# Attention and a routed expert layer on eight cores: the value mixing moved ahead of the transposes, the exponents ahead of the turned copies

## The chip, the cores and the metric

The kernel runs on all 8 cores of one Trainium2 chip. Each core computes one of eight independent inputs with the same program, and the cores exchange nothing. The metric is device time in microseconds (us) of the slowest core. All times of instructions are microseconds from the start of the span of the profiled core.

## What is computed

For each of the eight inputs x (512 tokens of 128 values) the kernel computes one transformer layer:

```python
x = x + attention(layernorm(x))     # 16 heads of 64, one shared key/value head, rotary positions, causal
x = x + experts(layernorm(x))       # top 2 of 8 low-rank experts on a common gated FFN of 512

q = rope(x @ Wq) * 64 ** -0.5       # 16 heads
k, v = rope(x @ Wk), x @ Wv         # one head
attn = softmax(where(causal, -max, q @ k.T))
out = (attn @ v) @ Wo
```

The change lies in the attention part alone.

## The kernel before

Each engine has its own list of instructions, written out by hand, and starts them strictly in that order; an instruction that waits for a semaphore holds back all that stands behind it on its engine. SyncE (SP) issues DMAs.

**Rounds and steps.** The 16 heads are 8 pairs, and two pairs make a couple. The tokens are two halves of 2 tiles of 128. A *round* r (0 to 7) is one half of the tokens times one couple of pairs: rounds 0 to 3 are the first half of the tokens, rounds 4 to 7 the second. A round has 4 *steps*, one tile of tokens and one pair of heads each; step n = 4r + s. The first and second step (s = 0, 1) are the first tile, the third and fourth (s = 2, 3) the second. In the second half of the tokens a row of scores has 384 values (first two steps) or 512 (last two). "Round 5, step 3" below is the third step of round 5.

**What a step does, engine by engine.**
- TensorE: `score` (L1035) makes the scores of both heads of step n in PSUM. `turn_probs` (L1054) transposes the exponents of step n - 2 on TensorE into PSUM. In steps 3 and 4 `mix_values` (L1066) multiplies the turned exponents of round r - 1 with v: pair 0 in step 3, pair 1 in step 4.
- VectorE: `row_max` (L525) reads the scores, adds the mask, writes them to SBUF (`probs`) and leaves the negative row maximum in `neg_max`.
- ScalarE: `exponents` (L849) turns `probs` into exponents with their row sums; `copy_turned` (L859) copies what `turn_probs` left in PSUM to SBUF (`probs_T`).

**Once in a round.** TensorE projects the next round's queries in step 1 (`project_queries`, L995); VectorE multiplies them with the rotary tables (`scale_queries`, L463), GpSimd (POOL) adds the halves (`rotate`, L308); in step 3 TensorE transposes them (`transpose_queries`, L1021), ScalarE copies the high parts (`high_queries`, L837: L840 and L841) and VectorE subtracts them to get the low parts (`split_queries`, L488: L492 and L494), each behind its copy. The low parts must stand before the next round's scores.

**The inverses of the row sums.** VectorE takes reciprocals step by step and, in the next round's step 1, transposes them (`flip_inverse`, L546). SP writes them to DRAM (L270) and reads them back broadcast (L275, `inv_wide`). In step 1 of the round after, `scale_heads` (L558) multiplies the mixed values with them, at the head of VectorE's list for that step; TensorE then applies Wo (`project_heads`, L1084, step 2) and VectorE adds to x (`add_to_x`, step 2).

**Waits that matter here.** In rounds 0 to 3 the turned exponents have two PSUM buffers; from round 4 on they fill both banks, and `turn_probs` of a step needs `copy_turned` of the step before it:

```python
wait_reuse(pe, probs_T_ready, m - 1 if r < COUPLES else m)      # L1059, in turn_probs(m)
```

`mix_values` of pair 0 needs `copy_turned` up to the third step of the round before, pair 1 all four (L1073); pair 0 also needs `add_to_x` of two rounds before (L1071). `split_queries` stands on VectorE behind `row_max` of step 3 and ahead of `row_max` of step 4.

**Extra work.** In round 5 VectorE takes the statistics of the first half's new x behind `split_queries` (step 3), and normalises behind `row_max` (step 4), ahead of `scale_heads` of round 6. Round 7 projects no queries; its steps hold the experts' first pieces, among them `turn_masks` (L1135), which TensorE does at the end of step 4, ahead of the last turned exponents.

Of the kernel before, what the change touches and what calls it, by code (L numbers as in the profile page):

```python
# [39 lines left out]
ROUNDS = HALVES * COUPLES  # L40
# [49 lines left out]
def layer(nc, x_dram, wkv_dram, wq_dram, wo_dram, gate_dram, down_drams, rope_dram, inv_dram, out_dram):  # L90
    with ExitStack() as ctx:
# [712 lines left out]
        def _(act):  # L804
# [54 lines left out]
            def copy_turned(m):  # L859

                r, s, l, p, i = step_of(m)
                if s == 0:
                    wait_reuse(act, heads_in_psum, r - 1)
                act.wait_ge(probs_turned, m + 1)
                nc.scalar.activation(  # L865
                    probs_T[r % 2][:, 2 * p:2 * p + 2, 0:i + 1, l * P:(l + 1) * P],
                    turned(m).rearrange("p h (j q) -> p h j q", q=P), ACT.Copy) \
                    .then_inc(probs_T_ready, 1)
# [64 lines left out]
            for n in range(STEPS):  # L933
                r, s, l, p, i = step_of(n)
                if n == 3:
                    high_keys(1)
                if n == 2 or (s == 2 and 1 <= r < ROUNDS - 1):
                    high_queries(r + 1)
                if s >= 2:
                    copy_turned(n - 2)  # L940
                exponents(n)
                if s < 2 and n >= 2:
                    copy_turned(n - 2)

                if r == COUPLES + 2 and s == 3:
                    copy_normalised(0)
                if r == COUPLES + 3 and s == 0:
                    copy_logits(0)
                if r == COUPLES + 3 and s == 2:
                    share_ratio(0)  # L950
                    high_ranks(0)
                if r == COUPLES + 3 and s == 3:
                    copy_masks(0)
# [34 lines left out]
        def _(pe):  # L988
# [249 lines left out]
            for n in range(STEPS):  # L1238
                r, s, l, p, i = step_of(n)
# [15 lines left out]
                    project_queries(r + 1)  # L1255
                if s == 1 and r >= 2:
                    project_heads(r - 2)
                if s == 2 and 1 <= r < ROUNDS - 1:
                    transpose_queries(r + 1)
                if r == COUPLES + 3 and s == 2:  # L1260
                    rank_inputs(0)
                if n >= 2:
                    turn_probs(n - 2)
                if n == ROUND_STEPS + 2:
                    pe.wait_ge(wo_loaded, 16)

# [3 lines left out]
                    mix_values(r - 1, 0)  # L1270
                if s == 3 and r >= 1:
                    mix_values(r - 1, 1)

                if r == COUPLES + 2 and s == 3:
                    turn_normalised(0)
# [120 lines left out]
```

## Time and profile before

| | |
|---|---|
| median of 3 runs | 140.2 us (139.78 to 140.51) |
| the profiled execution | 139.45 us |
| its span, slowest core (core 5) | 137.4 us; the other cores 135.3 to 137.4 |
| granted TensorE clock, mean by core | 0.987 to 1.000 of 2.4 GHz; core 5: 1.000 |
| busy share of the span | TensorE matmul 89%, TensorE weight load 76%, VectorE 70%, ScalarE 64%, GpSimd 28% |
| chain that ended last, by engine | TensorE 58%, DMA 13%, ScalarE 8%, VectorE 8% |

A busy share is a mean over the whole span. The stages differ: rounds 1 to 3 last some 8.6 us each, round 5 12.4 us; the experts' part follows from about 95 us on. In the chain, the DMA share lies in rounds 1 to 4, and TensorE holds most of it from 51 us on. In the lines below, "idle before <-releaser" at the end of a line gives how long the engine stood idle just before that instruction, and what ended the idle time. PE is TensorE's matmul, PEld its weight load, DVE VectorE, ACT ScalarE.

### The profile page before, as it was taken

The page shows a single profiled execution, that of the slowest core. Times are in us where ns is not written, and L with a number is a line of the kernel's source. Part 1 is how long each engine was busy: PE and PEld are TensorE (multiplying, and loading weights), DVE is VectorE, ACT ScalarE, POOL GpSimd, SP SyncE. Part 2 cuts the span into 40 slices and gives each one's busy share as a digit, 9 for nine tenths or more (in the row PEclk, how much of TensorE's full clock was granted, in tenths as well). Part 3 has the DMA queues.
Part 4 walks back from the last instruction along what each step waited for, and adds up shares of the span by engine and source line. Part 5 has one row for each costly group of instructions (what it writes and reads, how often), then busy time and mean ns, then how long its engine had stood idle before and what let it go on. Part 6 is the DMA issues. An engine that isn't in the chain of part 4 may idle for free.

```text
span 137.4 us, 2802 instructions; the slowest of 8 cores (135.3 to 137.4 us)
## 1 busy us (share of the span) xinstructions
PE 122.9 (89%) x896; PEld 104.6 (76%) x896; DVE 95.9 (70%) x357; ACT 88.2 (64%) x240; POOL 38.0 (28%) x64
## 2 busy tenths in 40 slices
PE   5855766996979979999999999999999999999991
PEld 5744755695776957896798788779799998999880
DVE  0778799576796796969896668865246997369423
ACT  3215998876868789999769789689514761088010
POOL 5117903206035072072219900000632000720000
PEclk9999999999999999999999999999999999999999
DMA  4799500200202002002002000200200000000101
GB/s 90 189 260 266 200 0 6 71 8 8 69 1 78 3 4 76 5 1 76 2 1 65 19 0 1 79 5 1 67 9 5 0 0 0 0 0 5 38 2 41
DMA packets 9343, 6.02 MB, mean 44 GB/s; under 512 B 1264, under 2 KB 8432, under 8 KB 9328
## 3 DMA queue, kind: packets, MB, share of 16 engines
q1 hardware_dynamic: 8768, 5.45, 14.1%
q10 hardware_dynamic: 560, 0.39, 1.2%
q8 instruction: 7, 0.11, 0.3%
q14 instruction: 8, 0.07, 0.2%
HBM read 5.54 MB, written 0.29 MB: 42 GB/s over the span
## 4 chain that ended last, share of the span: by engine, by line
PE 58%; DMA 13%; ACT 8%; DVE 8%; issue 5%; SPq 4%; POOL 1%; DVEq 0%; ACTq 0%; POOLq 0%
PE psum L1078 11%; PE psum L1062 9%; DMA inv_wide<-inverses 8%; PE psum L1119 7%; PE psum L1120 7%; PE psum L1121 7%; PE psum L1048 5%; ACT probs L856 4%; PE psum L1050 4%; DMA inverses<-inv_turned 3%; PE psum L1088 3%; SPq L270 2%; DMA x<-in_x 2%; DVE probs L534 2%; ACT probs_T L865 2%
## 5 line engine op out<-in xcount | busy, mean ns | idle before, releaser
L856 ACT ACTIVATE probs<-probs,neg_max 128x128 f32<-128x128 f32 (+3 forms) x64 | 35.2, 556 | 7.7 <-DVE neg_max L534 7.5
L534 DVE CUSTOM_DVE_ANT_0 probs<-psum,mask 128x128 f32<-128x128 f32 (+3 forms) x64 | 28.7, 486 | 8.0 <-PE psum L1050 7.8
L1048 PE MATMUL psum<-k_hi,q_split 128*128 128x256 f32 (+2 forms) x64 | 22.8, 368 | 2.7 <-DVE q_split L485 1.4
L865 ACT ACTIVATE probs_T<-psum 128x256 f32<-128x256 f32 (+3 forms) x32 | 22.2, 694 | 4.2 <-PE psum L1062 4.0
L1062 PE MATMUL psum<-ident,probs 128*128 128x128 f32 x160 | 22.8, 273 | 0.4 <-ACT probs_T L865 0.3
L1078 PE MATMUL psum<-probs_T,v 128*64 128x256 f32 (+1 forms) x192 | 20.6, 352 | 0.0
L1062 PEld LDWEIGHTS psum<-ident,probs 128*128 128x128 f32 x160 | 18.6, 141 | 2.3 <-issue 1.1
L1050 PE MATMUL psum<-k_lo,q_split 128*128 128x256 f32 (+2 forms) x64 | 19.9, 323 | 0.0
L1078 PEld LDWEIGHTS psum<-probs_T,v 128*64 128x64 f32 x192 | 12.4, 136 | 7.1 <-issue 2.0
L1048 PEld LDWEIGHTS psum<-k_hi,q_split 128*128 128x128 f32 x64 | 12.0, 188 | 5.5 <-issue 3.7
L314 POOL TENSOR_TENSOR q_rot<-q_cos,q_sin 128x256 f32<-128x256 f32 x6 | 4.4, 730 | 36.3 <-DVE q_sin L475 36.3
L1050 PEld LDWEIGHTS psum<-k_lo,q_split 128*128 128x128 f32 x64 | 12.1, 189 | 0.4
L856 ACT ACTIVATION_READ_ACCUMULATOR probs<-probs,neg_max 128x1 f32 x64 | 12.3, 191 | 0.0
L379 POOL TENSOR_TENSOR zm_hi<-mask_T,z_hi 128x256 fp32r<-128x256 f32 x4 | 2.9, 733 | 30.8 <-DVE zm_lo L653 30.8
L566 DVE TENSOR_TENSOR heads_T<-psum,inv_wide 128x512 f32<-128x512 f32 x8 | 5.5, 691 | 7.5 <-DMA inv_wide<-inverses 5.9
L902 ACT ACTIVATE gated<-psum 128x256 f32<-128x256 f32 x16 | 6.0, 385 | 7.0 <-PE psum L1121 6.7
L1030 PE MATMUL psum<-ident,q_rot 128*128 128x128 f32 x32 | 5.1, 283 | 4.8 <-POOL q_rot L315 4.3
L661 DVE TENSOR_TENSOR hidden<-gated,psum 128x256 f32<-128x256 f32 x16 | 6.6, 418 | 3.2 <-ACT gated L902 3.2
L1030 PEld LDWEIGHTS psum<-ident,q_rot 128*128 128x128 f32 x32 | 3.5, 140 | 6.6 <-POOL q_rot L315 5.7
L1088 PE MATMUL psum<-wo,heads_T 128*128 128x128 f32 x64 | 8.4, 274 | 0.0
L999 PE MATMUL psum<-wq,xnT 128*128 128x256 f32 x32 | 8.2, 379 | 0.0
L1088 PEld LDWEIGHTS psum<-wo,heads_T 128*128 128x128 f32 x64 | 8.0, 191 | 0.0
(166 smaller groups left out, 265.8 us busy)
## 6 DMA issues: line engine op xcount, KB each, us to landing
inv_wide<-inverses SPq DMA_DIRECT2D x16, 128.0 KB, 3.1
wo<-in_wo SPq DMA_DIRECT2D x1, 512.0 KB, 9.2
inverses<-inv_turned SPq DMA_DIRECT2D x32, 1.0 KB
wq<-in_wq SPq DMA_DIRECT2D x1, 256.0 KB, 6.4
w_gate<-in_w_gate SPq DMA_DIRECT2D x1, 256.0 KB, 8.3
w_up<-in_w_up SPq DMA_DIRECT2D x1, 256.0 KB, 7.2
b_gate<-in_b_gate SPq DMA_DIRECT2D x1, 256.0 KB, 7.4
b_up<-in_b_up SPq DMA_DIRECT2D x1, 256.0 KB, 6.9
```

What stands on the lines that cost most here:

```text
L534: nc.vector.tensor_tensor_reduce(out=probs[s][:, h, 0:(i + 1) * P], in0=scores(n)[:, h, 0:(i + 1) * P], in1=mask[:, S - (i + 1) * P:], sca ...
L856: nc.scalar.activation(at, at, ACT.Exp, bias=neg_max[:, s, h:h + 1], scale=-1.0, accum_out=row_sum[:, s, h:h + 1]).then_inc(exp_done, 1)
L865: nc.scalar.activation(probs_T[r % 2][:, 2 * p:2 * p + 2, 0:i + 1, l * P:(l + 1) * P], turned(m).rearrange("p h (j q) -> p h j q", q=P), A ...
L1030: last = nc.tensor.transpose(out, q_rot[:, 2 * s:2 * s + 2, :].rearrange("p h d -> p (h d)"), ident[:, :])
L1048: nc.tensor.matmul(out, q, k_hi[:, 0:seen_keys(i)], start=h == 0 or not together, stop=False, skip_group_check=True)
L1050: last = nc.tensor.matmul(out, q, k_lo[:, 0:seen_keys(i)], start=False, stop=h == 1 or not together, skip_group_check=True)
L1062: last = nc.tensor.transpose(turned(m)[:, h, j * P:(j + 1) * P], probs[s][:, h, j * P:(j + 1) * P], ident[:, :])
L1078: last = nc.tensor.matmul(mixed[h * DH:(h + 1) * DH, p * HS + lo:(p + 1) * HS], v[:, j, :], probs_T[r % 2][:, 2 * p + h, j, lo:HS], start= ...
L1088: last = nc.tensor.matmul(mixed[:, l * P:(l + 1) * P], heads_T[:, (p * HT + l) * P:(p * HT + l + 1) * P], wo[:, 2 * (r % COUPLES) + p, :], ...
L1119: nc.tensor.matmul(out, w_hi[n][:, at], hi, start=start, stop=False, **more)
L1120: nc.tensor.matmul(out, w_hi[n][:, at], lo, start=False, stop=False, **more)
L1121: return nc.tensor.matmul(out, w_lo[n][:, at], hi, start=False, stop=stop, **more)
```

## The change

Only the two hand-written lists of ScalarE and TensorE are touched, in their loops over the steps. No instruction is added or removed, and VectorE's, GpSimd's and SP's lists stay as they are.

```diff
 # ScalarE, for step n
                 if n == 3:
                     high_keys(1)
-                if n == 2 or (s == 2 and 1 <= r < ROUNDS - 1):
+                if n == 2:
                     high_queries(r + 1)
-                if s >= 2:
-                    copy_turned(n - 2)
                 exponents(n)
-                if s < 2 and n >= 2:
+                if s == 2 and 1 <= r < ROUNDS - 1:
+                    high_queries(r + 1)
+                if n >= 2:
                     copy_turned(n - 2)
```

```diff
 # TensorE, for step n, behind score(n)
-                if s == 2 and 1 <= r < ROUNDS - 1:
-                    transpose_queries(r + 1)
                 if r == COUPLES + 3 and s == 2:
                     rank_inputs(0)
-                if n >= 2:
-                    turn_probs(n - 2)
...
                 if s == 2 and r >= 1:
                     mix_values(r - 1, 0)
                 if s == 3 and r >= 1:
                     mix_values(r - 1, 1)
+                if s == 2 and 1 <= r < ROUNDS - 1:
+                    transpose_queries(r + 1)
+                if n >= 2:
+                    turn_probs(n - 2)
```

TensorE's list in round 5, from the third step's last score matmul to the fourth step's first, before (L1030 transposes the queries, L1062 the exponents, L1078 mixes; `probs0` is the buffer of the round's first step, `probs_T0` the turned exponents of round 4):

```order
L1050 MATMUL psum<-k_lo,q_split1 128x512
L1030 MATMUL psum<-ident,q_rot 128x128 x4
L1062 MATMUL psum<-ident,probs0 128x128 x6
L1078 MATMUL psum<-probs_T0,v 64x256 x6
L1078 MATMUL psum<-probs_T0,v 64x128 x2
L1048 MATMUL psum<-k_hi,q_split1 128x512
```

The same place now:

```order
L1050 MATMUL psum<-k_lo,q_split1 128x512
L1078 MATMUL psum<-probs_T0,v 64x256 x6
L1078 MATMUL psum<-probs_T0,v 64x128 x2
L1030 MATMUL psum<-ident,q_rot 128x128 x4
L1062 MATMUL psum<-ident,probs0 128x128 x6
L1048 MATMUL psum<-k_hi,q_split1 128x512
```

The mixing has moved ahead of the transposes of queries and exponents; the trace shows each of these eight matmuls as two records, hence its x16.

ScalarE's list over round 5's steps 2 to 4, before (L856 exponents, 384 wide in step 2 and 512 wide in steps 3 and 4; L840 and L841 the queries' high parts; L865 the turned copies):

```order
L856 ACTIVATE probs1,row_sum<-probs1,neg_max 128x384 x2
L865 ACTIVATE probs_T0<-psum 128x8x128
L840 ACTIVATE q_split0<-psum 64x512
L841 ACTIVATE q_split0<-psum 64x512
L865 ACTIVATE probs_T1<-psum 128x2x3x128
L856 ACTIVATE probs2,row_sum<-probs2,neg_max 128x512 x2
L865 ACTIVATE probs_T1<-psum 128x2x3x128
L856 ACTIVATE probs3,row_sum<-probs3,neg_max 128x512 x2
```

And now:

```order
L856 ACTIVATE probs1,row_sum<-probs1,neg_max 128x384 x2
L865 ACTIVATE probs_T0<-psum 128x8x128
L856 ACTIVATE probs2,row_sum<-probs2,neg_max 128x512 x2
L840 ACTIVATE q_split0<-psum 64x512
L841 ACTIVATE q_split0<-psum 64x512
L865 ACTIVATE probs_T1<-psum 128x2x3x128
L856 ACTIVATE probs3,row_sum<-probs3,neg_max 128x512 x2
L865 ACTIVATE probs_T1<-psum 128x2x3x128
```

The exponents of steps 3 and 4 have moved up, ahead of the queries' copies and of the turned copy of their step.

TensorE at the end of round 7, from the fourth step's last score matmul on, before (L1144 turns the masks, the second L1062 row is behind the loop):

```order
L1050 MATMUL psum<-k_lo,q_split1 128x512
L1062 MATMUL psum<-ident,probs1 128x128 x6
L1078 MATMUL psum<-probs_T0,v 64x256 x6
L1078 MATMUL psum<-probs_T0,v 64x128 x2
L1144 MATMUL psum<-ident,mask_wide 128x128 x4
L1062 MATMUL psum<-ident,probs2 128x128 x8
```

And now:

```order
L1050 MATMUL psum<-k_lo,q_split1 128x512
L1078 MATMUL psum<-probs_T0,v 64x256 x6
L1078 MATMUL psum<-probs_T0,v 64x128 x2
L1062 MATMUL psum<-ident,probs1 128x128 x6
L1144 MATMUL psum<-ident,mask_wide 128x128 x4
L1062 MATMUL psum<-ident,probs2 128x128 x8
```

Between the transposes of `probs1` and those of `probs2` only the masks are left.

## Rows read from the trace of the kernel before

**Rows 1.** Windows of core 5: start:end, us, busy us (count) PE, PEld, DVE, ACT, POOL, clock, DMA, GB/s

```profile
57.70:70.10 12.40, 12.40 (x95) 10.09 (x94) 10.62 (x39) 10.08 (x23) 3.97 (x5) 1.00 0.08 22
...
94.00:101.00 7.00, 7.00 (x67) 5.80 (x65) 2.41 (x8) 3.69 (x5) 3.49 (x5) 1.00 0.13 38
```

**Rows 2.** Timeline, round 3 into 4: start, us, engine, line, [idle before <-releaser]

```profile
42.18 0.59 ACT L840 ACTIVATE q_split<-psum 64x512 fp32r<-64x512 f32 x1 [0.58 <-PE psum L1030]
...
43.69 0.50 ACT L856 ACTIVATE probs<-probs,neg_max 128x256 f32<-128x256 f32 x1
...
45.76 0.69 DVE L566 TENSOR_TENSOR heads_T<-psum,inv_wide 128x512 f32<-128x512 f32 x1 [0.68 <-DMA inv_wide<-inverses]
```

**Rows 3.** Timeline, end of round 0, ScalarE and VectorE

```profile
19.64 0.38 ACT L865 ACTIVATE probs_T<-psum 128x256 f32<-128x256 f32 x1
...
21.02 0.17 DVE L544 RECIPROCAL row_inv<-row_sum 128x2 f32<-128x2 f32 x1 [0.20 <-ACT probs L856]
```

**Rows 4.** Timeline, TensorE, round 4 step 3 and round 5 step 1

```profile
50.47 0.66 PE L1030 MATMUL psum<-ident,q_rot 128*128 128x128 f32 x4 [0.45 <-POOL q_rot L315]
...
51.41 0.85 PE L1062 MATMUL psum<-ident,probs 128*128 128x128 f32 x6 [0.29 <-ACT probs_T L865]
...
57.25 1.04 PE L1062 MATMUL psum<-ident,probs 128*128 128x128 f32 x8
```

**Rows 5.** Timeline, ScalarE and VectorE, round 4 steps 2 to 4

```profile
50.69 0.57 ACT L865 ACTIVATE probs_T<-psum 128x512 f32<-128x512 f32 x1
...
51.17 0.58 ACT L840 ACTIVATE q_split<-psum 64x512 fp32r<-64x512 f32 x1
...
51.78 0.68 DVE L492 TENSOR_TENSOR q_split<-psum,q_split 64x512 fp32r<-64x512 f32 x1 [0.23 <-ACT q_split L840]
...
53.09 0.71 ACT L856 ACTIVATE probs<-probs,neg_max 128x512 f32<-128x512 f32 x1
...
54.23 0.69 DVE L534 CUSTOM_DVE_ANT_0 probs<-psum,mask 128x512 f32<-128x512 f32 x1 [1.06 <-PE psum L1050]
...
54.88 0.81 ACT L865 ACTIVATE probs_T<-psum 128x768 f32<-128x768 f32 x1 [0.28 <-PE psum L1062]
```

**Rows 6.** Timeline, TensorE, rounds 5 to 7

```profile
61.51 0.60 PE L1030 MATMUL psum<-ident,q_rot 128*128 128x128 f32 x4
62.07 0.85 PE L1062 MATMUL psum<-ident,probs 128*128 128x128 f32 x6
62.85 1.73 PE L1078 MATMUL psum<-probs_T,v 128*64 128x256 f32 x16
...
72.08 1.04 PE L1062 MATMUL psum<-ident,probs 128*128 128x128 f32 x8
...
73.88 0.60 PE L1030 MATMUL psum<-ident,q_rot 128*128 128x128 f32 x4
...
81.30 1.03 PE L1062 MATMUL psum<-ident,probs 128*128 128x128 f32 x8
```

**Rows 7.** Timeline, VectorE and ScalarE, round 5 step 3 to round 6 step 1

```profile
62.14 0.59 ACT L840 ACTIVATE q_split<-psum 64x512 fp32r<-64x512 f32 x1 [0.22 <-PE psum L1030]
...
63.13 0.68 DVE L492 TENSOR_TENSOR q_split<-psum,q_split 64x512 fp32r<-64x512 f32 x1
...
65.75 0.69 DVE L534 CUSTOM_DVE_ANT_0 probs<-psum,mask 128x512 f32<-128x512 f32 x1 [0.22 <-PE psum L1050]
...
68.96 0.56 DVE L534 CUSTOM_DVE_ANT_0 probs<-psum,mask 128x384 f32<-128x384 f32 x1
...
69.62 0.62 ACT L856 ACTIVATE probs<-probs,neg_max 128x384 f32<-128x384 f32 x1 [1.00 <-DVE neg_max L534]
...
70.84 1.00 ACT L865 ACTIVATE probs_T<-psum 128x1024 f32<-128x1024 f32 x1
```

**Rows 8.** Timeline, ScalarE and TensorE, end of round 7

```profile
91.36 0.81 ACT L865 ACTIVATE probs_T<-psum 128x768 f32<-128x768 f32 x1 [0.55 <-PE psum L1062]
...
93.42 1.04 PE L1062 MATMUL psum<-ident,probs 128*128 128x128 f32 x8
```

## The prediction

> **What bounds the kernel now.** I read the page first, then the chain that ended last, then the timelines of TensorE, ScalarE and VectorE side by side, round by round. They show three regimes.
>
> Rounds 1 to 3 hang on the trip of the inverses through DRAM. At the head of step 1 VectorE stands idle for `inv_wide` (0.68 us before round 4's `scale_heads`) and only then takes the row maxima and sends the next inverses off [rows 2]. What the other engines do in these rounds costs nothing as long as VectorE gets there before the data.
>
> From round 5 on TensorE's list sets the pace: 12.40 us busy in a stretch of 12.40 [rows 1]. Step follows step with one small wait, between the query transposes and the transposes of exponents (61.51 to 62.07, 0.56 us; four transposes last 0.60 with their tail and eight 1.04, so that each adds 0.11 and four need 0.44) [rows 6].
>
> Round 4 lies between. TensorE waits 0.45 us for GpSimd's rotated queries and 0.29 us for a turned copy [rows 4], and ScalarE and VectorE run a chain nearly as long as TensorE's list.
>
> **What the change moves.** Counts stay equal, so it can only shift waits. Three things happen in step 3. The mixing, whose inputs are two steps old, fills TensorE's waits for queries and copies. The query transposes, and with them `high_queries`, `split_queries` and, behind these, step 4's `row_max`, come later by the length of a mixing (1.73 us with its tail [rows 6]; I take 1.75). And each turned copy now stands behind the exponents of its step. From round 4 on the next transposes need that copy, so a path grows that did not exist: exponents, query copies, splits, row maxima, exponents, copy, transposes. I follow it through each round; what counts is whether the copy lands before TensorE arrives.
>
> **End of round 0: 0.15 us gained.** The copy at 19.64 [rows 3] moves behind step 4's exponents, on whose sums VectorE waits 0.20 us for the first flip of the inverses (21.02). At most these 0.20 us are won, at least nothing; I take 0.15, since the row maximum ahead of those exponents soon binds. The inverses' trip hands this on to rounds 1 to 4.
>
> **Rounds 1 to 3: nothing.** Exponents of 256 (0.50 us each, two of them [rows 2]) now precede `high_queries`. Of this 1 us ScalarE had 0.58 idle waiting for TensorE; so the splits come 0.4 us later, under the 0.68 us for which VectorE waits at 45.76. If that cover were gone, each excess would be paid in three rounds. TensorE's earlier mixing buys nothing here.
>
> **Round 4: 0.5 us lost.** ScalarE's copy of step 2 starts at 50.69; the next instruction can go at 51.17 [rows 5]. It is now the pair of step 3's exponents, 2 x 0.71 = 1.4 us, and `high_queries` starts at 52.58. The low parts follow 0.61 behind (51.17 to 51.78), two at 0.69 each: 53.19 to 54.57. Step 4's row maximum thus starts at 54.57 instead of 54.23: the 1.06 us that VectorE waited for scores is used up and 0.34 more. Its exponents can start 0.78 later (0.69 and the 0.08 of the readout), at 55.35, and take 1.4: 56.76. Only then comes the turned copy of 768, 0.81 us, and TensorE starts 0.15 us behind a copy's end (50.69 + 0.57 to 51.41 [rows 4, 5]): 57.72. Before, these transposes started at 57.25 [rows 4]. What TensorE saved (0.45 and 0.29) is spent waiting here, and 0.47 on top.
>
> **Round 5: 1.1 us more.** All starts 0.47 late. The query transposes were at 61.51 [rows 6], now 61.51 + 0.47 + 1.75 = 63.73. `high_queries` follows 0.63 behind (61.51 to 62.14), the first split 0.61 behind that: 64.97, where it was 63.13 [rows 7]. From there to round 6's first row maximum VectorE has splits, statistics, row maximum, normalising and `scale_heads`: 63.13 to 68.96, 5.83 us, of which only 0.22 is waiting (at 65.75). So the row maximum comes at 64.97 + 5.61 = 70.58, 1.62 late. Its exponents start 0.66 behind and take 1.22 (68.96, 69.62, 70.84), then the copy of 1024, 1.00, and 0.15: step 2's transposes at 73.61 instead of 72.08 [rows 6], 1.53 late. Of this 1.06 is new.
>
> **Round 6: 0.1 us more.** The query transposes go at 73.88 + 1.53 + 1.75 = 77.16. The same chain without the normalising: 0.63 + 0.61 + 1.38 + 0.78 + 1.4 + 0.96 = 5.76 us to round 7's first transposes, 82.92. TensorE gets there at 81.30 + 1.53 = 82.83 [rows 6], as round 7 projects no queries.
>
> **Round 7: 0.65 us more.** At the end of step 4 the transposes stood ahead of the mixing, which hid their copy (91.36 [rows 8]). Now they stand behind it, 1.75 later, and only the masks lie between them and the next transposes. The copy starts at 91.36 + 1.75 = 93.11, ends 0.81 later, and 0.15 behind it TensorE goes on: 94.07 instead of 93.42. The exponents of step 4 are done by then.
>
> **Entering and leaving the mixing: nothing, 0.3 us either way.** The mixing's 64-column form costs a gap at both ends. Behind transposes it is 0.12 us (0.78 from 62.07 to 62.85, less six times 0.11 [rows 6]). Behind scores the trace has no such place; the nearest row is this one, and a longer last matmul can only add. Leaving into transposes in place of scores may give it back. With 0.04 us for each of eight mixings I keep 0.3 for the range.
>
> **The sum.** -0.15 + 0.47 + 1.06 + 0.1 + 0.65 = +2.1 us. Behind round 7 TensorE's list runs without a break (7.00 busy of 7.00 [rows 1]), so nothing gives it back. Against the profiled execution's 139.45 us this is 141.55. The median of the runs is 0.75 above that execution, so **142.3 us** is predicted, 1.5% slower. About 0.5%, 0.7 us, can be told from no change.
>
> How much room TensorE has decides whether late copies are paid. By its matmuls it has 0.1 us in round 5 [rows 1, 6]. The Trainium skill ("Trainium Kernel Development and Optimization", Performance Expectations) holds matmul busy time for a bad measure of distance to the limit and takes the weight loads' busy share; by that share, 10.09 of 12.40 us, 2.3 us a round would be free and the late copies of rounds 4 to 7 would vanish in them, which leaves the 0.15 gained. I side with the rows: the starts of matmuls follow one another with no gap that a wait could fill.
>
> **Rivals.**
> 1. *Faster: the waits go and every copy is in time.* TensorE's 0.45 and 0.29 us in round 4, 0.12 each in rounds 5 and 6 and the 0.15 of round 0 make 1.1: 139.1 us. It decides at step 1 of rounds 5 and 6: the copies must land 0.5 and 1.5 us sooner than I work out. For it: VectorE idles 1.06 us at 54.23. Against it: from 63.13 to 68.96 it idles 0.22. Chance 0.09.
> 2. *No change: TensorE absorbs the late copies.* Only round 0's gain and some of round 7's loss remain: 139.9 to 140.7 us. It needs slack in TensorE's list that its matmul rows deny. Chance 0.14.
> 3. *Slower still: the inverses' trip breaks too.* If the splits of rounds 1 to 3 come later than the 0.68 us of cover, as when `high_queries` must wait for the transposes behind the mixing as well, `scale_heads` and each later flip slip. With 0.3 us of excess in three rounds: 143.2 us. Against it: the mixings there are half as long. Chance 0.12.
> 4. *The clock falls.* At the end of round 7 transposes, masks, a wait and transposes follow without a mixing between. In the trace the granted clock is 1.00 in both stretches of [rows 1], the level of 2.4 GHz. At 1.2 GHz the 7.00 us of rows 1 would take up to 7 more: 149 us at the worst. Against it: the masks stand beside transposes before as well, at 93 us, and the stretch behind them kept the clock. Chance 0.02.
>
> That the change doesn't do what it says is excluded: both lists are written by hand, and the moved rows stand in them.
>
> **How the numbers follow.** The forecast has 0.63. Its terms reach from: round 0, 0 to 0.2 gained; round 4, from 0 (TensorE's saved 0.74 covers it) to 0.6; round 5, 0.6 to 1.5; round 6, 0 to 0.3; round 7, 0.5 to 0.9; the gaps, 0.3 either way. Taken together, not all at one end, that is 141.1 to 143.4. The range goes down to 140.3 to take in the upper half of rival 2, and to 143.5 to hold rival 3's likely price. Rival 1 and most of rival 2 that falls below, with rival 4, are what is left out. Faster by over 0.5%: 0.10 (rival 1 and a little). Within 0.5%: 0.15. Slower: 0.75.
>
> **What would show it.** Right: in round 4 no idle on TensorE before the query transposes, but some 0.5 us before the transposes of round 5's step 1, released by ScalarE's L865; some 1.1 us in all before those of round 6's steps 1 and 2; 0.6 us before the last but one L1062 of round 7; VectorE never idle before step 4's row maximum; `high_queries` starting behind L856. Round 5 to 6 takes 13.4 us from L1030 to L1030 instead of 12.4. Wrong: TensorE idle nowhere in rounds 5 to 7, `inv_wide` arriving at a VectorE that is still busy in rounds 2 to 4, or a clock under 1.00 from 90 us on.

## The result, and the profile after

| | before | after |
|---|---|---|
| median of the runs compared | 139.99 us (4 runs) | 142.42 us (141.78 to 142.62, 4 runs) |
| ratio, with its 95% interval | | 1.0173 [1.0134, 1.0212] |
| the profiled execution, its span | 139.45, 137.4 us (core 5) | 142.39, 140.4 us (core 6) |
| chain that ended last | TensorE 58%, DMA 13%, ScalarE 8%, VectorE 8% | TensorE 47%, VectorE 18%, ScalarE 17%, DMA 8% |

The change costs 2.4 us. Where they arise is best seen core by core. The cores reach round 4 over 2 us apart (45.4 to 47.5 us before, 45.5 to 48.1 now), but the flip of the inverses on VectorE (L550, once in a round, in step 1) is a mark that they share. From the flip in round 4 to the end of a core's span there were 89.9 us before (89.9 to 90.0 over the eight cores), and 92.2 now (on all eight). Up to that flip the eight cores took 46.72 us on average before and 46.79 now. So the loss lies in the second half of the tokens, on every core alike.

The page of the changed kernel, granted clock in 40 slices and the chain that ended last by engine:

```profile
PEclk9999999999999999999999999999999999999999
PE 47%; DVE 18%; ACT 17%; DMA 8%; issue 5%; SPq 2%; ACTq 0%; DVEq 0%
```

The clock stayed where it was. Less of the chain lies on TensorE (47% in place of 58%), more on VectorE and ScalarE (18% and 17% in place of 8% each). The table of waits says where (us in total, times, longest):

```profile
DVE q_split L492 <- ACT q_split L840: 9.0, 6, 1.8
...
PE psum L1062 <- ACT probs_T L865: 3.0, 6, 0.6
```

Before, the first of these was 4.3 us and the second a single wait of 0.3 us. The 4.3 us for which TensorE waited for the rotated queries (L1030 behind GpSimd's L315), nearly all of them in rounds 1 to 3, have fallen to one wait of 0.5 us. On the other cores all three sums move the same way. TensorE's timeline of core 6, rounds 4 to 7:

```profile
50.93 0.87 PE L1078 MATMUL psum<-probs_T,v 128*64 128x256 f32 x8 [0.46 <-DVE x L555]
...
55.37 0.84 PE L1062 MATMUL psum<-ident,probs 128*128 128x128 f32 x6 [0.59 <-ACT probs_T L865]
...
58.38 1.06 PE L1062 MATMUL psum<-ident,probs 128*128 128x128 f32 x8 [0.58 <-ACT probs_T L865]
...
64.44 0.66 PE L1030 MATMUL psum<-ident,q_rot 128*128 128x128 f32 x4
...
71.34 1.06 PE L1062 MATMUL psum<-ident,probs 128*128 128x128 f32 x8 [0.62 <-ACT probs_T L865]
...
74.39 1.06 PE L1062 MATMUL psum<-ident,probs 128*128 128x128 f32 x8 [0.39 <-ACT probs_T L865]
...
77.97 0.66 PE L1030 MATMUL psum<-ident,q_rot 128*128 128x128 f32 x4
...
83.87 1.06 PE L1062 MATMUL psum<-ident,probs 128*128 128x128 f32 x8 [0.24 <-ACT probs_T L865]
...
86.80 1.04 PE L1062 MATMUL psum<-ident,probs 128*128 128x128 f32 x8
...
96.32 1.07 PE L1062 MATMUL psum<-ident,probs 128*128 128x128 f32 x8 [0.55 <-ACT probs_T L865]
```

They answer to [rows 4, 6, 8]. In rounds 4 to 6 no transposes of exponents had to wait before but those of round 4, step 3; now those of round 4's step 4, of round 5's step 1 and of round 6's steps 1 and 2 wait, each for a turned copy (L865), and in round 7 those of step 1 and the first behind the loop. What makes the copies late stands on ScalarE and VectorE, the same core, round 5 step 3 to round 6 step 1:

```profile
64.40 0.71 ACT L856 ACTIVATE probs<-probs,neg_max 128x512 f32<-128x512 f32 x1
...
65.14 0.59 ACT L840 ACTIVATE q_split<-psum 64x512 fp32r<-64x512 f32 x1
...
65.76 0.68 DVE L492 TENSOR_TENSOR q_split<-psum,q_split 64x512 fp32r<-64x512 f32 x1 [1.49 <-ACT q_split L840]
...
68.19 0.69 DVE L534 CUSTOM_DVE_ANT_0 probs<-psum,mask 128x512 f32<-128x512 f32 x1
...
68.98 0.72 ACT L856 ACTIVATE probs<-probs,neg_max 128x512 f32<-128x512 f32 x1 [1.80 <-DVE neg_max L534]
...
70.78 0.68 DVE L566 TENSOR_TENSOR heads_T<-psum,inv_wide 128x512 f32<-128x512 f32 x1
71.38 0.55 DVE L534 CUSTOM_DVE_ANT_0 probs<-psum,mask 128x384 f32<-128x384 f32 x1
...
73.25 1.00 ACT L865 ACTIVATE probs_T<-psum 128x1024 f32<-128x1024 f32 x1
```

Read it downwards: VectorE waits 1.49 us for the query copy, then works from 65.76 to 71.38 without a break (5.62 us; the prediction had 5.61); ScalarE idles 1.80 us behind that, and the copy of 73.25 is the one for which TensorE waits at 74.39 [rows 7 for the same places before].

### The profile page after: what moved, and what is told of

Read it like the earlier page. It is cut to its first block, busy times and chain, and to the rows that moved or that the text cites. A ratio compares the mean times of both kernels' runs of the same rounds, so it can differ in the third digit from the quotient of the medians.

```text
span 140.4 us, 2802 instructions; the slowest of 8 cores (137.7 to 140.4 us)
## 1 busy us (share of the span) xinstructions
PE 126.0 (90%) x896; PEld 106.5 (76%) x896; DVE 95.9 (68%) x357; ACT 88.6 (63%) x240; POOL 37.8 (27%) x64
## 4 chain that ended last, share of the span: by engine, by line
PE 47%; DVE 18%; ACT 17%; DMA 8%; issue 5%; SPq 2%; ACTq 0%; DVEq 0%
ACT probs L856 12%; PE psum L1119 7%; PE psum L1120 7%; PE psum L1121 7%; PE psum L1062 6%; DVE probs L534 6%; DMA wq<-in_wq 5%; PE psum L1078 5%; DVE q_split L494 3%; ACT probs_T L865 3%; DVE q_split L492 3%; DMA inv_wide<-inverses 3%; PE psum L999 3%; PE psum L1088 3%; PE psum L1048 2%
## 5 line engine op out<-in xcount | busy, mean ns | idle before, releaser
L856 ACT ACTIVATE probs<-probs,neg_max 128x128 f32<-128x128 f32 (+3 forms) x64 | 35.4, 554 | 12.5 <-DVE neg_max L534 12.4
L1062 PE MATMUL psum<-ident,probs 128*128 128x128 f32 x160 | 23.3, 276 | 3.0 <-ACT probs_T L865 3.0
L865 ACT ACTIVATE probs_T<-psum 128x256 f32<-128x256 f32 (+3 forms) x32 | 22.1, 691 | 2.0 <-PE psum L1062 1.8
L1062 PEld LDWEIGHTS psum<-ident,probs 128*128 128x128 f32 x160 | 18.0, 141 | 6.2 <-issue 3.9
L1078 PE MATMUL psum<-probs_T,v 128*64 128x256 f32 (+1 forms) x192 | 20.6, 352 | 0.5 <-DVE x L555 0.5
L1078 PEld LDWEIGHTS psum<-probs_T,v 128*64 128x64 f32 x192 | 12.4, 136 | 8.8 <-issue 2.4
L856 ACT ACTIVATION_READ_ACCUMULATOR probs<-probs,neg_max 128x1 f32 x64 | 12.0, 188 | 0.0
L492 DVE TENSOR_TENSOR q_split<-psum,q_split 64x512 fp32r<-64x512 f32 x7 | 4.8, 684 | 9.0 <-ACT q_split L840 9.0
L999 PE MATMUL psum<-wq,xnT 128*128 128x256 f32 x32 | 10.1, 447 | 0.5 <-DMA wq<-in_wq 0.5
L999 PEld LDWEIGHTS psum<-wq,xnT 128*128 128x128 f32 x32 | 6.7, 224 | 1.7 <-DMA wq<-in_wq 1.1
```

Source lines behind the costliest of these rows:

```text
L856: nc.scalar.activation(at, at, ACT.Exp, bias=neg_max[:, s, h:h + 1], scale=-1.0, accum_out=row_sum[:, s, h:h + 1]).then_inc(exp_done, 1)
L865: nc.scalar.activation(probs_T[r % 2][:, 2 * p:2 * p + 2, 0:i + 1, l * P:(l + 1) * P], turned(m).rearrange("p h (j q) -> p h j q", q=P), A ...
L999: last = nc.tensor.matmul(projected[r][:, l * 2 * P:(l + 1) * 2 * P], xnT[:, i * P:(i + 1) * P], wq[:, c * 2 * P:(c + 1) * 2 * P], start=T ...
L1062: last = nc.tensor.transpose(turned(m)[:, h, j * P:(j + 1) * P], probs[s][:, h, j * P:(j + 1) * P], ident[:, :])
L1078: last = nc.tensor.matmul(mixed[h * DH:(h + 1) * DH, p * HS + lo:(p + 1) * HS], v[:, j, :], probs_T[r % 2][:, 2 * p + h, j, lo:HS], start= ...
```

## The experiments

The ten kernels of the experiments are compared by the marks of VectorE's L550 on the eight cores. "Round 5" is the time from the flip in round 5's step 1 to that in round 6's; round 7 is given with all that follows; round 2 is the least of the eight cores, the others are nearly the same on all eight. All are differences of starts of L550 rows, and of a core's span. e1's last two columns spread by 0.5 us over the cores, and from round 6 on the rows of e10 and e11 are those of their quickest cores, whose clock stayed up.

| kernel | round 2 | round 4 | round 5 | round 6 | 7 to the end | round 4's flip to the end |
|---|---|---|---|---|---|---|
| before | 7.71 | 10.22 | 12.38 | 12.55 | 54.75 | 89.9 |
| the change | 7.94 | 10.14 | 14.25 | 12.29 | 55.5 | 92.2 |
| e1: TensorE's part alone | 7.83 | 10.08 | 13.69 | 12.65 | 56.8 | 93.2 |
| e2: ScalarE's part alone | 7.95 | 11.0 | 13.56 | 13.06 | 55.2 | 92.9 |
| e3: queries early on both | 7.65 | 10.14 | 12.15 | 12.32 | 55.4 | 90.0 |
| e7: query copies early | 7.77 | 10.77 | 13.61 | 12.84 | 55.6 | 92.85 |
| e8: query transposes early | 7.95 | 10.15 | 14.21 | 12.28 | 55.5 | 92.15 |
| e4: last transposes back | 7.94 | 10.14 | 14.25 | 12.29 | 55.2 | 91.9 |
| e6: e3, round 7 old | 7.64 | 10.13 | 12.16 | 12.32 | 54.8 | 89.4 |
| e9: first half alone | 7.94 | 10.23 | 12.38 | 12.56 | 54.7 | 89.9 |
| e10: statistics and normalising later | 7.94 | 10.14 | 12.78 | 14.35 | 56.5 | 93.8 at the least |
| e11: normalising later | 7.94 | 10.13 | 12.96 | 15.35 | 55.8 | 94.3 at the least |

**Each engine's part alone: e1 and e2.** e1 has the new list of TensorE with ScalarE's old one, e2 the other way round; each takes one of the change's two lists back:

```diff
 # e1: ScalarE as before
-                if n == 2:
+                if n == 2 or (s == 2 and 1 <= r < ROUNDS - 1):
                     high_queries(r + 1)
+                if s >= 2:
+                    copy_turned(n - 2)
                 exponents(n)
-                if s == 2 and 1 <= r < ROUNDS - 1:
-                    high_queries(r + 1)
-                if n >= 2:
+                if s < 2 and n >= 2:
                     copy_turned(n - 2)
```

```diff
 # e2: TensorE as before, both ahead of the mixing
+                if s == 2 and 1 <= r < ROUNDS - 1:
+                    transpose_queries(r + 1)
...
+                if n >= 2:
+                    turn_probs(n - 2)
...
-                if s == 2 and 1 <= r < ROUNDS - 1:
-                    transpose_queries(r + 1)
-                if n >= 2:
-                    turn_probs(n - 2)
```

> TensorE's new order with ScalarE's old one. My theory (late queries delay VectorE's splits, and late copies stop TensorE): in step 3 the query transposes still come a mixing later, so round 5 still loses about 1.1 us, and round 7's last transposes still wait for their copy, 0.65 us; only round 4's loss goes, as the query copies no longer stand behind exponents. In round 7 ScalarE now holds the last exponents and the mask copy behind the late turned copy, up to 0.6 us more. Total 141.6 to 142.8 us, about 142.2: as slow as the whole change. Rival (ScalarE's order is what costs): 140.0. Rival (the gaps around the mixing in TensorE's list cost 2.4 us): 142.4, with TensorE busier and not waiting for ScalarE's L865.

Measured: 143.5 us, ratio 1.0265 [1.0208, 1.0322]. Slower than before, as expected, and slower than the whole change by more than expected. ScalarE now holds step 4's exponents behind a copy that has to wait for late transposes, and at the end of round 7 that delays the last flip and with it the inverses' trip. VectorE's timeline in e1 (core 1; before, the first of these rows had no wait and the second one of 3.43 us):

```profile
97.26 0.17 DVE L544 RECIPROCAL row_inv<-row_sum 128x2 f32<-128x2 f32 x1 [1.20 <-ACT probs L856]
...
103.98 0.69 DVE L566 TENSOR_TENSOR heads_T<-psum,inv_wide 128x512 f32<-128x512 f32 x1 [4.26 <-DMA inv_wide<-inverses]
```

> ScalarE's new order with TensorE's old one. My theory: the query copies stand behind the exponents, so that the splits come about 1.4 us late in round 4 and 1.8 late in round 5, nearly as late as in the whole change, and the turned copies stand behind the exponents too: round 4 loses 0.6, round 5 1.0, round 6 0.4, round 7 0.35: 142.3 us (141.7 to 142.9). So each half alone costs about as much as both. Rival (the two halves add up, TensorE's order costing most): 140.3 to 141.0. Rival (the gaps around the mixing are the cost, and these are as before here): 140.0.

Measured: 143.99 us, ratio 1.0283 [1.023, 1.0337], over the expected range. The transposes, still ahead of the mixing, wait for copies that now come behind the exponents: in round 4, and in rounds 5 and 6 for another 0.32 to 0.39 us each time. TensorE's timeline in e2 (core 2), round 4 steps 3 and 4:

```profile
53.52 0.84 PE L1062 MATMUL psum<-ident,probs 128*128 128x128 f32 x6 [0.28 <-ACT probs_T L865]
...
56.86 0.85 PE L1062 MATMUL psum<-ident,probs 128*128 128x128 f32 x6 [0.57 <-ACT probs_T L865]
```

So the two parts belong together: either alone costs some 3.0 to 3.3 us from round 4's flip on, the two together 2.3. The costs do not add.

**The queries: e3, e7 and e8.** In the change, e3 puts both query moves back and leaves the transposes and copies of exponents where the change has them; e7 puts back ScalarE's line alone, e8 TensorE's lines alone:

```diff
 # ScalarE: e3 and e7
-                if n == 2:
+                if n == 2 or (s == 2 and 1 <= r < ROUNDS - 1):
                     high_queries(r + 1)
                 exponents(n)
-                if s == 2 and 1 <= r < ROUNDS - 1:
-                    high_queries(r + 1)
 # TensorE: e3 and e8, ahead of the mixing in place of behind it
+                if s == 2 and 1 <= r < ROUNDS - 1:
+                    transpose_queries(r + 1)
...
-                if s == 2 and 1 <= r < ROUNDS - 1:
-                    transpose_queries(r + 1)
```

> The change, but the query transposes stay ahead of the mixing and the query copies ahead of the exponents; turned copies stay behind the exponents, transposes of exponents behind the mixing. My theory: the splits come on time again, so the losses of rounds 4 to 6 vanish (some 0.3 us of old waits won there), round 7's 0.65 us stay: 140.2 us (139.8 to 140.7). Rival (turned copies behind exponents are the cost by themselves): 142 or more. Rival (gaps around the mixing): 142.4, as these are as in the change.

Measured: 140.31 us, ratio 1.0009 [0.9975, 1.0044], and 90.0 us from round 4's flip on. The late queries are the cause: with them early on both engines, 2.2 of the 2.3 us are back, and rounds 4, 5 and 6 are even 0.08, 0.23 and 0.23 us shorter than before the change.

> The change, with ScalarE's query copies alone put back ahead of step 3's exponents; the query transposes stay behind the mixing on TensorE. My theory: the transposes behind the mixing hold the splits back by themselves, nearly as far as exponents and transposes together, since both ways of being late end at about the same time; from the flip of round 4's step 1 to the end 92.2 us (give or take 0.3; before 89.9, the change 92.2), round 5's flip interval about 14.0 us, 142.3 us in all. ScalarE's exponents of step 3 now stand behind copies that wait for TensorE, so it can also be a little worse than the change. Rival: ScalarE's order is the cause of the lateness: 90.5 us of second half and a round 5 of 12.6 us.

Measured: 143.81 us in one run, 92.85 us from round 4's flip on, round 5 13.61. Nothing is won, as the theory had it, but 0.65 is lost beside the change, twice what the expectation allowed. Rounds 4 and 5 together last what they last in the change (24.38 against 24.39); the loss is round 6's. ScalarE's timeline in e7 (core 0), round 5 step 3:

```profile
65.89 0.59 ACT L840 ACTIVATE q_split<-psum 64x512 fp32r<-64x512 f32 x1 [2.04 <-PE psum L1030]
...
67.12 0.72 ACT L856 ACTIVATE probs<-probs,neg_max 128x512 f32<-128x512 f32 x1
```

ScalarE stands idle for 2.04 us ahead of the copy, and step 3's exponents, whose row maximum VectorE had begun at 63.64, stand behind it.

> The change, with TensorE's query transposes alone put back ahead of the mixing; ScalarE's query copies stay behind step 3's exponents. My theory: the copies behind the exponents alone hold the splits back about as far (in round 5 the exponents of step 3 end 0.1 us ahead of the query transposes' landing in the changed kernel): 92.1 us of second half, round 5's flip interval 14.0 to 14.25 us, 142.2 us in all. Rival: TensorE's order is the cause: 90.5 us of second half and a round 5 of 12.6 us.

Measured: 141.8 us in one run, 92.15 us from round 4's flip on, round 5 14.21: the change's own times to 0.05 us. TensorE's order of the queries alone is worth nothing. TensorE and ScalarE in e8 (core 7), round 5 step 3:

```profile
62.23 0.60 PE L1030 MATMUL psum<-ident,q_rot 128*128 128x128 f32 x4
...
64.55 0.19 ACT L856 ACTIVATION_READ_ACCUMULATOR probs<-probs,neg_max 128x1 f32 x1
64.64 0.57 ACT L840 ACTIVATE q_split<-psum 64x512 fp32r<-64x512 f32 x1
```

The transposes are done at 62.83, and the copy starts at 64.64, right behind the exponents. In the changed kernel the exponents end at 65.11 (64.40 and 0.71) and the transposes at 65.10 (64.44 and 0.66): two equally late paths to one instruction. Undoing either leaves the other. Round 2 tells a smaller thing by the same three kernels: 7.65 and 7.77 us where ScalarE's copies are early, 7.95 where they stand behind the exponents.

**Round 7: e4 and e6.** e4 puts the last step's transposes back ahead of its mixing, on TensorE alone. e6 is e3 with steps 3 and 4 of round 7 in the old order on both engines.

```diff
 # TensorE: e4, ahead of the mixing of the last step
+                if n == STEPS - 1:
+                    turn_probs(n - 2)
...
-                if n >= 2:
+                if 2 <= n < STEPS - 1:
                     turn_probs(n - 2)
```

```diff
 # e6 against e3: TensorE ahead of the mixing, ScalarE ahead of exponents
+                if n >= STEPS - 2:
+                    turn_probs(n - 2)      # copy_turned(n - 2) on ScalarE
...
-                if n >= 2:
+                if 2 <= n < STEPS - 2:
                     turn_probs(n - 2)      # copy_turned(n - 2)
```

> The change, but in the very last step (round 7, step 4) TensorE transposes ahead of the mixing again. My theory: the copy hides under the mixing again as far as the exponents ahead of it on ScalarE allow: 0.3 to 0.65 us of 142.4 come back, 141.9 us, and TensorE's wait ahead of the last but one group of exponent transposes falls from 0.55 us to under 0.3. Rival (the end of round 7 is hidden by something later): 142.4.

Measured: ratio 1.0151 [1.0089, 1.0213], an interval that holds the change's own 1.0173, so the total tells nothing. The marks do: 91.9 us from round 4's flip on, 0.3 back, the lower end of what was expected. (Ahead of that mark the cores of this execution lie up to 3.7 us apart, 46.1 to 49.8.) What keeps the rest back is mostly step 3, which e4 left new. ScalarE and TensorE in e4 (core 0), round 7 step 4:

```profile
90.20 0.81 ACT L865 ACTIVATE probs_T<-psum 128x768 f32<-128x768 f32 x1 [0.92 <-PE psum L1062]
...
90.64 0.40 PE L1050 MATMUL psum<-k_lo,q_split 128*128 128x512 f32 x1
91.16 0.85 PE L1062 MATMUL psum<-ident,probs 128*128 128x128 f32 x6
```

The copy waits for step 3's transposes, still behind their mixing, and step 4's transposes wait for the copy: they start 0.52 us behind the last score, 0.23 before the change (90.28 to 90.51), so 0.29 is lost there. The transposes behind the masks start 0.12 later than before the change (0.62 behind the masks' start in place of 0.50), as their copy still stands behind step 4's exponents on ScalarE.

> The change, but in rounds 1 to 6 the query transposes stand ahead of the mixing and the query copies ahead of the exponents, as before the change, and in round 7 steps 3 and 4 have the whole old order on TensorE and ScalarE. My theory: the loss comes from the late queries (rounds 4 to 6) and from the late last transposes (round 7); with both taken back, what is left is the mixing ahead of the transposes of exponents in rounds 1 to 6, which took some 0.5 us out of the second half without round 7 (flip intervals 10.14, 12.15, 12.32 against 10.22, 12.38, 12.55 before: 0.08 + 0.23 + 0.23), less what round 7 at the end costs. From the flip of round 4's step 1 to the end of the span 89.4 us (before 89.9, the version with early queries 90.0); 139.2 to 139.5 us in all, a ratio of about 0.996. Rival: round 7's order is worth nothing, because TensorE then waits elsewhere: 89.9 to 90.0 us of second half, ratio 1.000 or more.

Measured: 89.4 us from round 4's flip on, on all eight cores between 89.3 and 89.5. The theory's 89.4 is met, the rival's 89.9 to 90.0 excluded: round 7's order, steps 3 and 4 on both engines, costs 0.6 us (e3 against e6). In e3, core 5, TensorE's timeline shows the wait that goes:

```profile
94.13 1.07 PE L1062 MATMUL psum<-ident,probs 128*128 128x128 f32 x8 [0.56 <-ACT probs_T L865]
```

In total e6 is 139.75 us against 139.96, ratio 0.9991 [0.9956, 1.0026]. Its second half is 0.5 us shorter than that of the kernel before, but the runs can't tell the total from no change: in its profile the flip of round 4 comes between 44.9 and 47.3 us on the eight cores, and that scatter of the first half sets which core is slowest.

Where e6's 0.5 us comes from, TensorE's timeline in e6 shows (core 7, round 5, steps 3 and 4):

```profile
61.15 0.60 PE L1030 MATMUL psum<-ident,q_rot 128*128 128x128 f32 x4
61.68 1.73 PE L1078 MATMUL psum<-probs_T,v 128*64 128x256 f32 x16
63.34 0.88 PE L1062 MATMUL psum<-ident,probs 128*128 128x128 f32 x6
63.97 0.48 PE L1048 MATMUL psum<-k_hi,q_split 128*128 128x512 f32 x1
...
64.52 0.40 PE L1048 MATMUL psum<-k_hi,q_split 128*128 128x512 f32 x1
64.75 0.39 PE L1050 MATMUL psum<-k_lo,q_split 128*128 128x512 f32 x1
65.07 1.73 PE L1078 MATMUL psum<-probs_T,v 128*64 128x256 f32 x16
```

Six transposes ahead of scores hold TensorE for 0.63 us (63.34 to 63.97); ahead of the mixing they held it for 0.78 (62.07 to 62.85 [rows 6]). The mixing behind scores starts 0.32 behind the last score where scores follow one another at 0.23, so 0.09 is paid back in step 4; step 4's own transposes take 0.63 (66.74 to 67.37) in place of 0.75 (65.54 to 66.29). That is 0.18 of the 0.22 us that e6 gains in round 5.

**The first half alone: e9.** From round 4 on the old places of all the moves, on ScalarE as here and on TensorE likewise:

```diff
+                old = r >= COUPLES and s >= 2
-                if n == 2:
+                if n == 2 or (old and r < ROUNDS - 1 and s == 2):
                     high_queries(r + 1)
+                if old:
+                    copy_turned(n - 2)
                 exponents(n)
-                if s == 2 and 1 <= r < ROUNDS - 1:
+                if s == 2 and 1 <= r < COUPLES:
                     high_queries(r + 1)
-                if n >= 2:
+                if n >= 2 and not old:
                     copy_turned(n - 2)
```

> The change in rounds 0 to 3 alone; rounds 4 to 7 keep the old order on both engines. My theory: rounds 1 to 3 wait for the inverses' trip through DRAM on most cores and hide the later splits; where the trip does not bind, a round takes 7.95 us instead of 7.8. From the flip of round 4's step 1 to the end 89.9 us as before, 139.8 us in all, within 0.3 us of the kernel before. Rival (the trip breaks): the splits push scale_heads and each later flip back by 0.3 us a round: 140.8 us.

Measured: 140.55 us, ratio 1.0023 [0.9978, 1.0068], 89.9 us from round 4's flip on. No loss that can be told from none, and the trip doesn't break: the longest of rounds 1 to 3 on any core is 8.6 us, 9.65 before. Round 2 is 7.94 to 8.20 us where before it was 7.71 to 8.64: on cores whose inverses come early the later splits do cost 0.2 us a round, on the others they are hidden.

**VectorE's extra work: e10 and e11.** e10 takes statistics and normalising out of round 5, e11 the normalising alone:

```diff
-                if r == COUPLES + 1 and s == 2:
+                if r == COUPLES + 2 and s == 0:      # e10: row_stats, variances, ...
...
-                if r == COUPLES + 1 and s == 3:
+                if r == COUPLES + 2 and s == 1:      # normalise; in e11 s == 0
```

> The change, with VectorE's statistics moved from round 5's step 3 to round 6's step 1 and the normalising from round 5's step 4 to round 6's step 2. My theory: round 5's loss is paid because the late row maximum has statistics (1.01 us) and normalising (1.21 us) between it and the next row maxima on VectorE; with both gone from round 5, its flip interval falls from 14.25 to about 13.0 us, and round 6 takes the work over: its interval grows to some 13 us, and the time from the flip of round 4's step 1 to the end stays near 92.2 us, or comes down by up to 0.5 where VectorE idles at that place. Rival: round 5's loss is TensorE's own (the later transposes and mixing leave gaps whatever VectorE does): round 5 stays at 14.25 us, and round 6 with the added work is longer as well, above 92.5 us.

Measured: 144.82 us in one run. Round 5 is 12.78 (theory: about 13.0; rival: 14.25), so most of its loss, 1.47 of 1.87 us, does go through VectorE's extra work. But round 6 takes 14.35 us at the least, not 13, and 93.8 us from round 4's flip on are far over the expected 92.2. The normalising, now beside GpSimd's rotation, lasted 3.4 us (73.28 to 76.66 on core 2) in place of 1.2.

> The change, with only the normalising (five small steps, 1.2 us on VectorE) moved from round 5's step 4 to the end of round 6's step 1, where VectorE waits for scores and GpSimd is mostly idle; the statistics stay in round 5. My theory: the late row maximum of round 5's step 4 is passed on to round 6's first row maxima through this work, so round 5's flip interval falls by 1.2 us from 14.25 to 13.0, round 6's grows by no more than 0.5 (12.3 to 12.8), and the time from the flip of round 4's step 1 to the end falls from 92.2 to between 91.0 and 91.6 us. Where the five steps run beside GpSimd they may be as long as in the run before (3.3 us); then round 6 takes back most of it, 92 us or more, and the rows of VectorE show it. Rival (TensorE's own gaps make round 5 long): round 5 stays at 14.25.

Measured: 146.51 us in one run. Round 5 is 12.96, the theory's 13.0. Round 6 is 15.35 us on the three quickest cores: GpSimd was not idle there, and the case that the expectation named came, larger. VectorE and GpSimd in e11 (core 6), round 6 step 1:

```profile
69.71 0.15 DVE L451 TENSOR_TENSOR norm_tmp<-norm_tmp 128x2 f32<-128x2 f32 x1
69.89 0.73 DVE L453 TENSOR_TENSOR norm_tmp<-norm_tmp 128x2 f32<-128x2 f32 x1
70.66 0.66 DVE L443 TENSOR_SCALAR norm_tmp<-norm_tmp 128x2 f32<-128x2 f32 x1
71.35 0.51 DVE L445 TENSOR_TENSOR rstd<-norm_tmp 128x2 f32<-128x2 f32 x1
71.89 1.95 DVE L460 TENSOR_SCALAR xn<-x,mean_var,rstd 128x128 f32<-128x128 f32 x2
...
69.87 0.73 POOL L314 TENSOR_TENSOR q_rot<-q_cos,q_sin 128x256 f32<-128x256 f32 x1 [3.69 <-DVE q_sin L475]
70.56 0.73 POOL L315 TENSOR_TENSOR q_rot<-q_cos,q_sin 128x256 f32<-128x256 f32 x1
71.22 0.62 POOL L347 CAST b_up_hi<-b_up 128x512 fp32r<-128x512 f32 x1
71.92 1.29 POOL L349 TENSOR_TENSOR b_up_lo<-b_up,b_up_hi 128x512 fp32r<-128x512 f32 x1
```

The normalising takes 4.05 us (69.71 to 73.76, where the row maxima follow) in place of 1.2. So neither kernel tells what the change would cost without this work; both tell that in round 5 the work passes 1.3 to 1.5 us on (14.25 less 12.96 and 12.78).

## Why the prediction was right, and where its steps were off

Forecast 142.3 us, measured 142.42, in the range and on the predicted side. The mechanism is shown in the main: late queries, late splits, late row maxima, late exponents, late copies, and TensorE waits (e3 takes the first link away and gets 2.2 us back). The signs named ahead are there too: L1030 to L1030 takes 13.53 us from round 5 to 6 (64.44 to 77.97; 13.4 forecast, 12.37 before), some 0.6 us of waiting before round 5's step 1, 1.0 before round 6's steps 1 and 2, 0.55 before round 7's last but one L1062, and no idle time on VectorE before the row maxima of step 4. The size of the steps, from the timelines of core 5 before and core 6 after, counted from the flip of round 4 on each (VectorE's flip, ScalarE's copy and TensorE's transposes in round 7's step 2, before):

```profile
47.51 0.21 DVE L550 STREAM_TRANSPOSE inv_turned<-row_inv 128x32 f32<-128x32 f32 x1
...
83.38 1.00 ACT L865 ACTIVATE probs_T<-psum 128x1024 f32<-128x1024 f32 x1
...
84.52 1.06 PE L1062 MATMUL psum<-ident,probs 128*128 128x128 f32 x8
```

and after:

```profile
48.13 0.21 DVE L550 STREAM_TRANSPOSE inv_turned<-row_inv 128x32 f32<-128x32 f32 x1
```

| step | how measured | predicted | measured |
|---|---|---|---|
| round 4 | 58.38 - 48.13 against 57.25 - 47.51 | +0.47 | +0.51 |
| round 5 | 74.39 - 48.13 against 72.08 - 47.51, less round 4 | +1.06 | +1.18 |
| round 6 | 83.87 - 48.13 against 81.30 - 47.51, less both | +0.1 | +0.26 |
| round 7 | 96.32 - 48.13 against 93.42 - 47.51, less the three | +0.65 | +0.33 |
| all four | | +2.28 | +2.28 |

On all eight cores these rows lie within 0.03 us of each other, counted from their flips. That the sums agree is luck: rounds 6 and 7 miss by +0.16 and -0.32 and rounds 4 and 5 by +0.04 and +0.12. So is the nearness of the total: the forecast change was 2.1 us and the medians differ by 2.43, but the median of the kernel before came out at 139.99 us, not the 140.2 that the forecast built on. The table of flips divides the same loss otherwise (round 5 alone +1.87), since its marks are VectorE's: a flip waits for no turned copy, and the transposes of these rows do.

- *Round 4*: the size is right, the account of TensorE is not. The mixing was to fill its wait for the queries; it waited 0.46 us itself, for `add_to_x` (L555), so there the wait only changed its place, and step 4's transposes waited another 0.59 us (55.37), which no term had. The path through ScalarE and VectorE set the time all the same: in e8 the mixing does not wait (the query transposes do, 0.40 us on core 7, for GpSimd), and e8 is no faster. (On the other cores of the changed kernel TensorE gets to the mixing later and waits less, but the mixing starts 2.80 us behind the flip on all eight.)
- *Round 5*: the prediction hung it on the query transposes behind the mixing. That is half of it: step 3's exponents, ahead of the query copies, end within 0.01 us of them, and undoing either alone gains nothing (e7, e8). The prediction followed one path and missed the other.
- *Round 6 and 7*: mis-sized in opposite directions. Before, TensorE took 3.22 us from round 7's step 1 to its step 2 (81.30 to 84.52), now 2.93 (83.87 to 86.80): 0.29 is given back, which the prediction did not see. It read TensorE's list from round 5 on as without such waits; but before the change step 2's transposes in round 7 came 0.14 us behind the end of a turned copy (84.38) and 1.20 behind the start of Wo's matmuls (83.32), 0.89 in round 6 (71.19 to 72.08). The later TensorE no longer meets that wait. The last transposes then lose 0.62, near the 0.65 forecast, and e3 against e6 says 0.6.
- *Entering and leaving the mixing* was put at nothing, 0.3 either way. In e6, which gains 0.5 us in rounds 4 to 6 against the kernel before, it makes 0.18 of the 0.22 us of round 5. In the change that gain does not show: where a chain through VectorE sets the time, what TensorE saves it waits.
- *Round 0*: 0.15 gained was forecast. The 0.20 us wait of [rows 3] is gone, but the eight cores reach round 4's flip at the same mean time as before, 46.8 against 46.7. *Rounds 1 to 3*: nothing was forecast; round 2 lost 0.2 us on the quickest cores. Nothing of it shows in the mean; together the two terms were to give -0.15 and gave +0.07, too little to tell.
- *Rival 1* fell with the waits above: the copies came late for step 1 of rounds 5 and 6, and TensorE waited 0.58 and 0.62 us for them. *Rival 3* is out by e9. *Rival 4* is out: the granted clock of the changed kernel is 1.00 on all eight cores from 45 to 120 us.
- *Rival 2*, TensorE absorbing the late copies, fell. The windows of core 6, round 5 to round 6 (columns as in [rows 1]):

```profile
58.40:72.50 14.10, 13.48 (x102) 10.94 (x103) 10.54 (x38) 10.41 (x23) 3.98 (x5) 1.00 0.07 21
```

By the weight loads' share, the measure of the Trainium skill ("Trainium Kernel Development and Optimization", Performance Expectations), 3.2 us of this stretch were free (14.10 less 10.94). The trace doesn't bear that out as room for waiting: the 0.62 us that TensorE's matmuls are not busy is the one wait at 71.34, and TensorE's round is longer by about as much: from step 1's transposes to the next round's it takes 12.96 us (58.38 to 71.34), 12.37 before (57.25 to 69.62).

## What to carry to other kernels

On engines that work strictly in order, ask of a move what it puts *behind* a long instruction, and follow that to the next engine's list: here the queries, put behind 1.7 us of mixing on TensorE and 1.4 us of exponents on ScalarE, cost more than the waits that the move removed. When a step has two releasers, work out both; if they end together, undoing one shows nothing, and each half of a change alone can cost more than the whole. Compare kernels over a stretch behind a mark that all cores share: before and after the change the eight cores agreed within 0.15 us over it, and e6's 0.5 us, which whole runs could not tell from nothing, stood out.

## What the runs showed of the hardware

**VectorE beside GpSimd.** In e11 VectorE's steps end where GpSimd's instructions end: 70.62, 71.32 and 71.86 on VectorE, 70.60, 71.29 and 71.84 on GpSimd. A product of 128x2 values took 0.73 us there, and 0.16 in the kernel before. GpSimd's own instructions kept their length (0.73, 0.62 and 1.29 us, in the changed kernel 0.73, 0.61 and 1.28). The Trainium skill ("SBUF — State Buffer", Who interferes with whom) has VectorE contend with GpSimd for a shared pair of ports, an exclusive lock, where VectorE's instruction has two inputs in SBUF and GpSimd's reads SBUF, or where VectorE's runs in a two-port mode, which a tensor_scalar can; in that mode whoever issues first holds the pair for the whole instruction. The five steps are products of two inputs in SBUF or tensor_scalar, and the rows agree, though none shows the mode. The same page excepts instructions with at most one input in SBUF outside those modes, and the row maxima behind, which read PSUM, kept their 0.55 us beside GpSimd.

**The clock behind a wait.** In e11 TensorE waited 2.27 or 2.28 us in round 6 on every core, for L555. On three cores, core 6 among them, the granted clock stayed at 1.00, the level of 2.4 GHz. On the other five it fell to the level of 1.2 GHz; the windows of core 4 (columns as in [rows 1]):

```profile
76.00:78.00 2.00, 0.51 (x3) 0.07 (x1) 2.00 (x5) 0.05 (x1) 1.92 (x3) 1.00 0.37 110
78.00:80.00 2.00, 1.21 (x8) 0.73 (x10) 2.00 (x9) 2.00 (x5) 1.92 (x3) 0.85 0.01 4
80.00:82.00 2.00, 2.00 (x13) 1.30 (x10) 0.03 (x1) 1.57 (x5) 0.56 (x1) 0.50 0.04 8
82.00:84.00 2.00, 2.00 (x13) 1.79 (x11) 0.78 (x2) 1.37 (x3) 0.00 (x0) 0.80 0.00 0
```

Round 6 took 16.9 to 17.0 us on these five and 15.35 on the three, so the fall cost some 1.6 us behind a wait of 2.3; 0.3 of it came back later (94.3 us against 95.5 from round 4's flip to the end). In e10 the clock fell on four of eight cores behind a wait of 1.95 us (1.94 to 1.96 on all). The changed kernel's waits of 0.24 to 0.62 us in rounds 4 to 7 (core 6) left its clock at 1.00. What decides between the cores is not shown.
